# A gated recurrence with the value as one maximum from PSUM and its pairs skewed by one more

## The edit

The value is made as max(x + 0.5, sigmoid(x)) by one VectorE instruction that reads the hidden bank of PSUM, in place of two Relu, one Sigmoid of the negated part and a sum. ScalarE makes three tensors a unit in place of five, and PSUM banks and buffers are handed on by a semaphore for each of them. The tensors a and v of the three units are one tile each, so the first columns are treated in two instructions and cleared in one. The norms keep the statistics of both groups of a pair side by side: the small instructions and the power run once a pair on 128x8 instead of twice on 128x4. Rows are summed and normed two pairs ahead (G + 2) on VectorE and ScalarE and turned two pairs ahead on TensorE, after the output of G; a pair is closed in its own turn of the loop, after its scan. The order on VectorE is now: scan G, prepare G + 2, close G. The diff, cut to its core:

```diff
+class PairNorm:
+    def statistics(self, dve, j, r):
+        for t in range(TG):
+            i = dve.bn_stats(self.stats[:, j * TG + t, :], r[:, t * D:(t + 1) * D])
+        i.then_inc(self.step, 1)
+    def moments(self, dve, G):      # on [P, 2 * TG], once a pair
+        dve.scalar_tensor_tensor(sq, sq_e, self.eps * D, sq_o, ALU.add, ALU.add)
...
+        dve.scalar_tensor_tensor(self.var[:, :], sq, 1.0 / D, between, ALU.mult, ALU.add).then_inc(self.var_ready, 1)
...
 # recurrence, TensorE
+                def turn_x(G):
+                    for j in range(2):
+                        pe.wait_ge(mixed.applied[j], G + 1)
+                        if not isinstance(G, int) or G > 1:
+                            pe.wait_ge(res_ready, 2 * G + j - 3)
...
+                def project(G):
+                    for u in range(UNITS):
+                        if u < 2:
+                            pe.wait_ge(x_copied, 2 * G + u + 1)
+                        if again(G):
+                            pe.wait_ge(raised, UNITS * (G - 1) + u + 1)
+                            pe.wait_ge(a_ready, UNITS * (G - 1) + u + 1)
...
+                def body(G):
+                    if exists(G + 1):
+                        project(G + 1)
+                    output(G)
+                    if exists(G + 2):
+                        turn_x(G + 2)
...
 # recurrence, ScalarE
-                        act.activation(m[u][:, :], hidden_bank(u), ACT.Relu, bias=n[:, 0:1], scale=-1.0).then_inc(negated, 1)
-                        act.activation(r[u][:, :], hidden_bank(u), ACT.Relu, bias=bias[:, b, 0:1])
-                        act.activation(z[u][:, :], gate_bank(u), ACT.Sigmoid, bias=bias[:, b, 1:2])
-                        act.activation(a[u][:, :], gate_bank(u), ACT.Sigmoid, bias=n[:, 1:2], scale=-1.0)
-                        act.wait_ge(negated, UNITS * G + u + 1)
-                        act.activation(s[u][:, :], m[u][:, :], ACT.Sigmoid, scale=-1.0).then_inc(parts_ready, 1)
+                        act.wait_ge(projected, n)
+                            act.wait_ge(raised, before)
+                        act.activation(s[u][:, :], hidden_bank(u), ACT.Sigmoid, bias=bias[:, b, 0:1]).then_inc(s_ready, 1)
+                            act.wait_ge(gated, before)
+                        act.activation(z[u][:, :], gate_bank(u), ACT.Sigmoid, bias=bias[:, b, 1:2]).then_inc(z_ready, 1)
+                            act.wait_ge(scanned, before)
+                        act.activation(a[:, u, :], gate_bank(u), ACT.Sigmoid, bias=minus[:, b, 1:2], scale=-1.0)\
+                           .then_inc(a_ready, 1)
...
                 def body(G):
                     if exists(G + 1):
                         parts(G + 1)
-                    if again(G):
-                        finish(G - 1)
+                    if exists(G + 2):
+                        normalised(G + 2)
+                        copies(G + 2)
+                    finish(G)
...
 # recurrence, VectorE
-                        dve.tensor_tensor(v[u][:, :], r[u][:, :], s[u][:, :], ALU.add).then_inc(mix, 1)
+                        dve.scalar_tensor_tensor(v[:, u, :], hidden_bank(u), above[:, own(u), 0:1], s[u][:, :], ALU.add, ALU.max)\
+                           .then_inc(raised, 1)
...
+                def body(G):
+                    scan(G)
+                    if exists(G + 2):
+                        combine(G + 2)
+                    finish(G)
```

More of the change, by code:

```diff
@@ L258, in on_gpsimd, with __init__, at, on_scalar @@
             pool.tensor_tensor(self.offset[:, :], self.minus_mean[:, :], self.rstd[:, :], ALU.mult).then_inc(self.offset_ready, 1)
+class PairNorm:
+    STEPS = 4
+    def __init__(self, core, name, stack, eps, gain=None, shift=None, scalar=True):
+        sb = lambda nm, shape: core.sb(f"{name}_{nm}", shape, stack=stack)
+        N = 2 * TG
+        self.core, self.eps, self.gain, self.shift, self.scalar = core, eps, gain, shift, scalar
+        self.stats, self.t = sb("stats", [P, N, 6]), sb("t", [P, 4, N])
+        self.center, self.var, self.rstd = sb("center", [P, N]), sb("var", [P, N]), sb("rstd", [P, N])
+        self.step, self.var_ready, self.rstd_ready = (core.sem(f"{name}_{n}") for n in ("step", "var_ready", "rstd_ready"))
+        self.applied = [core.sem(f"{name}_applied{j}") for j in range(2)]
+        if scalar:
+            self.offset, self.offset_ready = sb("offset", [P, N]), core.sem(name + "_offset_ready")
+        if gain is not None:
+            self.gained, self.shifted = ([core.sem(f"{name}_{n}{j}") for j in range(2)] for n in ("gained", "shifted"))
+    def at(self, j, t):
+        return slice(j * TG + t, j * TG + t + 1)
+    def statistics(self, dve, j, r):
[3 more added lines that the diff above has]
+    def moments(self, dve, G):
+        base = G * self.STEPS + 2
+        mean_e, sq_e, mean_o, sq_o = (self.stats[:, :, i] for i in (1, 2, 4, 5))
+        sq, diff, total, between = (self.t[:, i, :] for i in range(4))
+        dve.wait_ge(self.step, base)
+        dve.scalar_tensor_tensor(sq, sq_e, self.eps * D, sq_o, ALU.add, ALU.add)
+        dve.tensor_tensor(diff, mean_e, mean_o, ALU.subtract)
+        dve.tensor_tensor(total, mean_e, mean_o, ALU.add).then_inc(self.step, 1)
+        dve.wait_ge(self.step, base + 1)
+        dve.scalar_tensor_tensor(between, diff, 0.25, diff, ALU.mult, ALU.mult)
+        dve.tensor_scalar(self.center[:, :], total, -0.5 if self.scalar else 0.5, None, ALU.mult).then_inc(self.step, 1)
+        dve.wait_ge(self.step, base + 2)
+        dve.scalar_tensor_tensor(self.var[:, :], sq, 1.0 / D, between, ALU.mult, ALU.add).then_inc(self.var_ready, 1)
+    def on_gpsimd(self, pool, G):
+        pool.wait_ge(self.var_ready, G + 1)
+        pool.tensor_tensor(self.rstd[:, :], self.var[:, :], self.core.half[:, :], ALU.pow).then_inc(self.rstd_ready, 1)
+        if self.scalar:
+            pool.wait_ge(self.rstd_ready, G + 1)
+            pool.tensor_tensor(self.offset[:, :], self.center[:, :], self.rstd[:, :], ALU.mult).then_inc(self.offset_ready, 1)
+    def on_scalar(self, act, G, j, r, out):
+        act.wait_ge(self.offset_ready, G + 1)
+        for t in range(TG):
+            i = act.activation(out[:, t, 0:D], r[:, t * D:(t + 1) * D], ACT.Identity, scale=self.rstd[:, self.at(j, t)],
+                               bias=self.offset[:, self.at(j, t)])
+        i.then_inc(self.applied[j], 1)
+    def on_vector(self, dve, G, j, r, out):
+        dve.wait_ge(self.rstd_ready, G + 1)
+        for t in range(TG):
+            i = dve.tensor_scalar(out[:, t, :], r[:, t * D:(t + 1) * D], self.center[:, self.at(j, t)], self.rstd[:, self.at(j, t)],
+                                  ALU.subtract, ALU.mult)
+        i.then_inc(self.applied[j], 1)
+    def gain_and_shift(self, dve, G, j, r, out):
+        tiles = tiled(r[:, :])
+        dve.wait_ge(self.applied[j], G + 1)
+        dve.tensor_tensor(tiles, tiles, self.gain.unsqueeze(1).to_broadcast([P, TG, D]), ALU.mult).then_inc(self.gained[j], 1)
+        dve.wait_ge(self.gained[j], G + 1)
+        dve.tensor_tensor(tiled(out), tiles, self.shift.unsqueeze(1).to_broadcast([P, TG, D]), ALU.add).then_inc(self.shifted[j], 1)
@@ L2091, in add, with recurrence @@
         dve.tensor_tensor(self.sum[j][:, :], self.sum[j][:, :], self.rows[j][:, 1, :], ALU.add).then_inc(self.used, 1)
-def recurrence(core, name, plan, returned):
+def recurrence(core, name, returned):
     nc, dram = core.nc, core.dram
@@ L2114, in recurrence @@
         xT = [sb(f"xT{j}", [P, GC]) for j in range(2)]
-        z, a, r, m, s, v, h = ([sb(f"{c}{u}", [P, GC]) for u in range(UNITS)] for c in "zarmsvh")
+        z, s = ([sb(f"{c}{u}", [P, GC]) for u in range(UNITS)] for c in "zs")
+        a, v = (sb(c, [P, UNITS, GC]) for c in "av")
+        h = [sb(f"h{u}", [P, GC]) for u in range(UNITS)]
+        firsts = lambda x, units: x[:, units, :].rearrange("p u (b s) -> p u b s", s=S)[:, :, :, 0]
         res = [sb(f"res{j}", [P, GC]) for j in range(2)]
@@ L2119, in recurrence @@
         bias = sb("bias", [P, 2, 2])
-        minus = sb("minus", [P, 2, 2])
+        minus, above = sb("minus", [P, 2, 2]), sb("above", [P, 2, 2])
         h0, g0 = sb("before", [P, 2]), sb("g_before", [P, 4, 2])
-        mixed = [Norm(core, name + f"mixed{j}", st, 1e-5, scalar=True) for j in range(2)]
-        norm = [Norm(core, name + f"norm{j}", st, 1e-5, scalar=True) for j in range(2)]
+        mixed, norm = (PairNorm(core, name + n, st, 1e-5) for n in ("mixed", "norm"))
         loaded, made, start = sem("loaded"), sem("made"), sem("start")
         x_turned, x_copied, projected = sem("x_turned"), sem("x_copied"), sem("projected")
-        negated, parts_ready, mix, scanned = sem("negated"), sem("parts_ready"), sem("mix"), sem("scanned")
+        s_ready, z_ready, a_ready, raised = sem("s_ready"), sem("z_ready"), sem("a_ready"), sem("raised")
+        begun, cut = sem("begun"), sem("cut")
+        gated, scanned = sem("gated"), sem("scanned")
```

(89 more changed lines are left out.)

47 lines of the change are left out of this document (17 added, 30 removed).

## The computation

```python
x = _layernorm(x + experts)                      # the norm "mixed"
hidden, gate = split(x @ W_hg.T + b_hg)          # 192 columns each
g(v) = v + 0.5 if v >= 0 else sigmoid(v)
h[s] = sigmoid(-gate[s]) * h[s-1] + sigmoid(gate[s]) * g(hidden[s])    # h[-1] = g(h0)
x = _layernorm(x + h @ W_out.T + b_out)          # the norm "norm"
```

## The kernel as it stood

| | us |
|---|---|
| median of three executions | 2402.46 |
| lowest and highest | 2401.25 and 2403.99 |
| the profiled execution's own time | 2403.42 |
| its span in the profile | 2401.6 |
| first and last scan of the recurrence start | 1724.4 and 1875.4 |
| TensorE busy in the span | 1883.0 (78%) |
| VectorE busy in the span | 1279.8 (53%) |
| ScalarE busy in the span | 1022.8 (43%) |
| GpSimd busy in the span | 632.0 (26%) |

### One profiled run, no edit

One profiled execution on the slowest core, in us unless ns is written; L12 is line 12 of the kernel. 1 busy time (PEld: TensorE's weight loads), 2 busy tenths in 40 slices (PEclk: granted clock), 3 DMA queues, 4 the chain that ended last, 5 costly groups with the idle time before them and its releaser, 6 DMA issues. The chain is left out here.

```text
span 2401.6 us, 45906 instructions
## 1 busy us (share of the span) xinstructions
PE 1883.0 (78%) x15488; PEld 1410.5 (59%) x15488; DVE 1279.8 (53%) x4181; ACT 1022.8 (43%) x1800; POOL 632.0 (26%) x708
## 2 busy tenths in 40 slices
PE   6999996999997897867715999999466488872940
PEld 3767764677775676555514999999234355551620
DVE  4666665466665697455533333333587444441138
ACT  2545553555554343434411222222577355541213
POOL 0000000000000011256652333333222135555632
PEclk9999998999999897877757999999777788885975
DMA  3111111111110210111114666665210242201235
GB/s 129 41 31 35 39 27 28 56 37 43 44 39 22 72 60 20 56 49 42 42 33 151 191 191 191 190 191 163 77 53 18 78 89 88 79 19 29 66 93 155
DMA packets 157281, 183.55 MB, mean 76 GB/s; under 512 B 59897, under 2 KB 90213, under 8 KB 156922
## 3 DMA queue, kind: packets, MB, share of 16 engines
q1 hardware_dynamic: 140028, 157.87, 22.5%
q0 software_dynamic: 14848, 20.19, 2.6%
q10 hardware_dynamic: 2304, 4.20, 0.5%
HBM read 112.70 MB, written 37.98 MB: 63 GB/s over the span
## 5 line engine op out<-in xcount | busy, mean ns | idle before, releaser
L1940 POOL DMA_INDIRECT first_out<-gated_y,gated_xs x144 | 139.8, 971 | 282.0 <-DVE gated_y L2044 257.9
L2033 DVE TENSOR_TENSOR gated_hT<-psum,gated_gate 128x512 f32<-128x512 f32 x144 | 99.7, 692 | 207.4 <-PE psum L1976 207.4
L1571 POOL DMA_INDIRECT first_in<-first_rows,first_index x128 | 129.1, 1009 | 104.6 <-DVE first_index L1557 64.4
L1571 POOL DMA_INDIRECT second_in<-second_ticket,second_index x128 | 125.0, 976 | 101.5 <-DVE second_index L1557 61.3
L1976 PE MATMUL psum<-gated_xT,gated_wg 128*128 128x256 f32 x576 | 149.0, 381 | 1.7 <-DMA gated_wu<-in_e_wu 1.7
L1976 PE MATMUL psum<-gated_xT,gated_wu 128*128 128x256 f32 x576 | 148.7, 381 | 0.0
L1988 PEld LDWEIGHTS psum<-gated_wd,gated_hT 128*128 128x128 f32 x1152 | 139.9, 192 | 4.9 <-DVE gated_hT L2033 1.3
L1988 PE MATMUL psum<-gated_wd,gated_hT 128*128 128x128 f32 x1152 | 140.3, 275 | 0.9 <-DVE gated_hT L2033 0.9
L2018 ACT ACTIVATE gated_gate<-psum 128x512 f32<-128x512 f32 x144 | 86.0, 597 | 124.1 <-PE psum L1976 124.1
L1976 PEld LDWEIGHTS psum<-gated_xT,gated_wu 128*128 128x128 f32 x576 | 110.0, 191 | 15.1
L255 POOL TENSOR_TENSOR rotary_norm_rstd<-rotary_norm_var,half 128x4 f32<-128x4 f32 x16 | 16.2, 1010 | 384.7 <-DVE rotary_norm_var L210 384.7
(11 more groups left out here) (411 smaller groups left out, 4662.5 us busy)
## 6 DMA issues: line engine op xcount, KB each, us to landing
gated_wg<-in_e_wg SPq DMA_DIRECT2D x72, 256.0 KB, 3.1
gated_wu<-in_e_wu SPq DMA_DIRECT2D x72, 256.0 KB, 3.6
gated_wd<-in_e_wd SPq DMA_DIRECT2D x72, 256.0 KB, 2.9
gated_xs<-first_in SPq DMA_DIRECT2D x72, 130.0 KB, 2.4
recurrence_picks_rows<-first_out SPq DMA_DIRECT2D x16, 512.0 KB, 3.8
returned<-context_zeros SPq DMA_DIRECT2D x16, 512.0 KB
last_rows<-returned SPq DMA_DIRECT2D x16, 512.0 KB, 4.4
strided_cT<-in_ctx_last SPq DMA_DIRECT2D x16, 320.0 KB, 3.3
```

What stands on the lines that cost most here:

```text
L1571: pool.indirect_dma_start(array, bass.IndirectOffsetOnAxis(ap=self.index[q][j][:, k, t:t + 1].bitcast(U32), axis=0), what, None, **bounds) ...
L1940: pool.indirect_dma_start(returned, bass.IndirectOffsetOnAxis(ap=xs[u][:, t, D:D + 1].bitcast(U32), axis=0), y[u % 2][:, t, :], None, boun ...
L2033: dve.tensor_tensor(hT[u % 2][:, 2 * m:2 * m + 2, :].rearrange("p k q -> p (k q)"), up_bank(m), gate[m][:, :], ALU.mult).then_inc(h_ready, 1)
```

## Measured

The kernel now needs 0.98% less time.

| | before | after |
|---|---|---|
| median of four executions, us | 2403.22 | 2377.56 |
| lowest and highest, us | 2401.25 and 2405.51 | 2377.02 and 2382.72 |
| profiled execution, own time and span, us | 2403.42, 2401.6 | 2382.72, 2380.9 |
| recurrence stage in the profile, us | 198.16 | 170.37 |

The change made the kernel 1.0% faster: the ratio is 0.9902, with a 95% interval from 0.989 to 0.9915.

The account below looks back on a forecast made before the run. VectorE was taken to bound the stage, occupied 18.6 us of each 21.37 us period. Six periods saving 23 us and a last one saving 5 us summed to 28 us, about 2374 us; predicted 2375 us, range 2367 to 2387 us.

Parts of the forecast that it names:

- 28 us forecast for the stage: Recurrence stage: 23 us from six periods plus 5 us from the last, giving about 2374 us for the kernel.
- six periods: Recurrence stage: six of seven periods save 3.8 us each, 23 us, as a period falls to 17.6 us.
- the last one: Last period of the recurrence: no rows left to add, output's matmuls stand bare; near 16 us, 5 us less.
- filling and draining: Start and end of the recurrence stage: taken as equal before and after.
- VectorE bounds the stage: Recurrence stage: VectorE was taken as the bound, occupied for 18.6 us of the 21.37 us between two scans.
- its own work falls from 18.6 to 17.0 us a period: VectorE, each period: two wider moment chains remain of four at 0.82 us, 1.6 us less.
- The waits go because ScalarE has six parts fewer and applies the norm earlier: VectorE's two waits before L2275, 2.77 us a period, should mostly go; ScalarE's six fewer activations are 3.4 us.
- 0.6 us of waits left in a period: VectorE, each period: 0.6 us allowed for remaining waits on top of 17.0 us, making 17.6 us.
- Nothing is won or lost by reading the value from PSUM: VectorE's value: three sums from PSUM replace three sums from SBUF, so nothing is won there.
- The feared way to slower: Moments-to-projection chain before TensorE's output exceeds two periods: each some 24 us, total 2421 us; slower by over 0.2% given 0.03.

## Review

### Why the prediction was right, and where its terms were off

The forecast was 2375 us, between 2367 and 2387 us, and the kernel took 2377.56 us where it had taken 2403.22 us. The direction and the size held, the size in part by luck. Of the 28 us forecast for the stage 27.8 came, but six periods gave 1.9 us less than their 23, the last one 0.4 us less than its 5, and filling and draining, put at nothing, gave 2.1 us.

**The main cause.** Before, a loop through ScalarE set the period of 21.37 us, with VectorE idle for 2.77 us in each: the scan of a pair's first unit (a pair's columns are worked in three units) released ScalarE, which made the pair's 15 parts (five gate and value tensors a unit), then wrote the second norm's result of the pair before, and only then could VectorE refill the residual buffers and go on to the next scan. With the value and ScalarE's order of before put back and only the pair norms kept, this loop stood again with the same 13.14 us from the scan's start to VectorE's second sum, and the period was 20.66 us. The change breaks the loop and then shortens VectorE's own work, which has become the limit: the period is 17.18 us with 0.21 us idle. The recurrence stage shrank by 27.8 us (198.16 to 170.37 us), of which the total shows 25.7.

**What each part is worth**, as stage length in the profiles (ScalarE's table load to the next stage's first VectorE instruction), one profile each:

| value | ScalarE's order | norms | stage, us | ratio to before |
|---|---|---|---|---|
| old | old | per group (the kernel before) | 198.16 | 1 |
| old | old | per pair | 194.60 | 1.0012 |
| new | old | per group | 179.42 | 0.9947 |
| new | new | per group | 179.41 | 0.9933 |
| old | new | per pair | 173.96 | 0.9936 |
| new | old | per pair | 171.18 | 0.9929 |
| new | new | per pair (the change) | 170.37 | 0.9902 |

In the rows with the old order each unit's parts also wait for that unit's scan as before, save in the last but one, which has the change's hand-over (only the decay waits for the scan). All rows but the first and the third also have the change's fewer instructions on the first columns. The parts don't add up. The new value takes 18.7 us from the old stage but only 3.6 us when the new order and the pair norms are there. The new order takes nothing on balance once the value is new without pair norms, 0.8 us with them; but with the old value and pair norms, order and hand-over together take 20.6 us. The pair norms take 3.6 us in the old loop and 9.0 us after it. Value and order are two cures for the same wait, and the norms pay in full only behind one of them. The ratios don't follow the stage: the old value put back costs 3.6 us of the stage but about 8 us of the total, and the old order 0.8 and about 6.

**Point by point.**
- *VectorE bounds the stage, and its own work falls from 18.6 to 17.0 us a period, 1.6 us by the norms.* The 17.0 held (with a norm for each group put back, the period was 1.87 us longer): after, 17.18 us with 0.21 idle. But as a statement on the kernel before it was incomplete: VectorE was the busiest engine, yet with only VectorE's norms shortened its period fell from 21.37 to 20.66 us, its waits rose from 22.8 to 27.5 us, and the stage lost 3.6 us where the same norms are worth 9.0 behind the cut loop. (The kernel took 2405.27 us, no less than before, because in its profile 518.5 us passed behind the stage against 511.1; that isn't the loop's doing.) The period was set by the loop, not by VectorE.
- *The waits go because ScalarE has six parts fewer and applies the norm earlier.* The waits went, but the two reasons were taken as one. The new value alone left no wait for ScalarE in the middle (period 18.84 us, 2386.71 us in all), and with the old value put back into the changed kernel they stayed away as well (17.28 us, 2382.85 us). Either suffices for eight pairs. With the old value ScalarE's own turn took 17.49 us, so its six parts fewer are what keeps it clear of VectorE's 17.2 (after, it waits about 2.8 us in each turn for GpSimd).
- *0.6 us of waits left in a period.* 0.2 were left, so the middle saved more than said: the five periods between the second scan and the seventh saved 4.1 to 4.2 us each, not 3.8.
- *Six periods save 3.8 us, 23 us in all.* The first of them saved only 0.24 us (21.02 to 20.78 us): there VectorE waits 2.51 and 1.31 us for the output's matmuls, which come late behind the projection of the second pair. So the six gave 21.1 us. The last period saved 4.6 us, near the 5 us forecast.
- *Filling and draining are equal.* This step failed, both ways: the first scan starts 4.1 us sooner after the stage's start (27.97 instead of 32.05 us), while from the last scan to the end it takes 2.0 us more (19.32 instead of 17.36 us). With a norm for each group put back that end was 1.2 us shorter. Another 1.0 us are VectorE's two waits for the last output, 5.93 us instead of 4.92 (6.00 with a norm for each group, so not by the pair norms): its matmuls took 6.33 us at a mean granted clock of 0.61, where before they took 5.37 us at 0.73. With the old value put back, the first scan came at 30.87 us: 2.9 of the 4.1 us are the six parts that ScalarE no longer makes for the first pair.
- *Nothing is won or lost by reading the value from PSUM.* Three of these instructions take 1.98 us where three sums took 1.81, about 0.2 us a period, given back by fewer instructions on the first columns. The Trainium skill, page VectorE: DVE Perf Modes, section Why PSUM operands drop a tier, has fp32 with a PSUM operand at the base rate, and its tier table the same for fp32 sums from SBUF; the trace agrees for sums, which take 0.69 us with one operand from PSUM as they do from SBUF. The value's instruction, which does two operations, takes 0.75 us.

**The feared way to slower** was a chain through GpSimd, ScalarE and TensorE that doesn't fit under two periods, 2421 us in all. It fits, barely. In the middle of the stage the last matmul of an output starts at 1787.22 us, and VectorE takes up that output at once:

```profile
1787.22 0.39 PE L2281 MATMUL psum<-recurrence_w_out,recurrence_h 128*128 128x128 f32 x2
```

```profile
1787.41 1.29 DVE L2373 TENSOR_TENSOR recurrence_res<-psum,X 128x512 f32<-128x512 f32 x2
```

The second of the two sums starts about 0.6 us later and needs that matmul's end at 1787.61, so some 0.4 us are left. With the old value in the new order such a wait of about 0.17 us shows in three of the middle periods.

**What stays open.** The total fell by less than the stage. Taking the stage from each median leaves 2205.1 us outside it for the kernel before and 2207.2 and 2206.7 us for the two measurements of the change, but 2210.7 us for the pair norms alone. On the chip of the other four runs it leaves 2202.6 us for the kernel before and 2204.1 (norm for each group), 2207.3 (new value alone), 2208.9 (old value) and 2210.6 us (old order). So some 1 to 8 us come back in stages that the change doesn't touch. The profiles point at the pair norms: in all five profiles with them the next stage has a granted TensorE clock of 0.66 in its third ten microseconds, between its two levels, and 512.1 to 518.5 us pass behind the recurrence; in the three with a norm for each group it is 1.00, and 511.1 to 512.1 us. How the end of the recurrence brings that about was not tried, and the low stretch alone doesn't set the length: the change's two profiles both have it, with 515.2 and 512.1 us. Nor was a second set of residual buffers tried in the kernel before, which would test the loop by its last link.

### What to carry to other kernels

An engine that is the busiest but idles by the same small wait in every period isn't yet the limit: follow that wait around the loop, from scan to scan, before counting instructions saved. Work taken off such an engine ahead of its wait turns into waiting until the loop is cut (here the shorter norms alone took 3.6 us from the stage; behind the cut loop, 9.0 us), and two changes that cut the same loop aren't worth their sum. Take the stage's length beside the total: the shorter norms alone gained 3.6 us in the stage, and 7.4 us more passed behind it. The Trainium skill says in the page Perfetto Trace Analysis, section Optimization Strategy, that the same gap repeating on the engine that should be saturated can mean too few buffers; here the gap of 1.95 and 0.82 us in every period was indeed a wait for the residual buffers, and it went by releasing them sooner.

### What the runs showed of the hardware

- The power on GpSimd for a pair (128x8) takes 1.64 us, for a group (128x4) it took 1.01 to 1.25 us in three kernels: twice the columns for a third to two thirds more time.
- VectorE's small instructions cost nearly the same on 128x8 as on 128x4: 0.17 against 0.16 us. From the first of them to the next large instruction a pair's norm takes 0.96 us (1803.63 to 1804.59); before, a group's took 0.82 us (1793.83 to 1794.65), and in the second norm 0.71 and 0.75 us.
- TensorE's granted clock can take another course in a stage whose code is the same, after another end of the stage before: 1.00 in the third ten microseconds in three kernels with a norm for each group, 0.66 in four with pair norms, though TensorE was about as busy in the ten before (8.33 us with the kernel before, 8.61 with the change).
